# One more unit in three f16 terms, and results and stores taken tile by tile at the end of a metaformer layer

**Profiler page.** One profiled execution on the slowest core, in us unless ns is written; L12 is line 12 of the kernel. 1 busy time (PEld: TensorE's weight loads), 2 busy tenths in 40 slices (PEclk: granted clock), 3 DMA queues, 4 the chain that ended last, 5 costly groups with the idle time before them and its releaser, 6 DMA issues.

```text
span 262.4 us, 5940 instructions; the slowest of 8 cores (258.1 to 262.4 us)
## 1 busy us (share of the span) xinstructions
PE 232.8 (89%) x2240; PEld 162.7 (62%) x2240; DVE 200.1 (76%) x540; ACT 189.6 (72%) x298; POOL 174.9 (67%) x148
## 2 busy tenths in 40 slices
PE   1539897999979999999999999999999999999772
PEld 0427455788846677678776777788789554442230
DVE  3769887959899979878788888777458898999102
ACT  2066761666879788989999898999855686667850
POOL 1154957755069879997989879899967001292892
PEclk9999999999999999999999999999999999999999
DMA  5999999200000000340000700007003300003036
GB/s 130 226 280 271 268 202 174 38 0 2 0 0 2 2 0 5 50 75 0 2 0 7 118 0 2 2 4 121 2 2 61 63 0 0 2 1 120 2 120 240
DMA packets 13678, 17.03 MB, mean 65 GB/s; under 512 B 3441, under 2 KB 12786, under 8 KB 13650
## 3 DMA queue, kind: packets, MB, share of 16 engines
q1 hardware_dynamic: 11392, 13.44, 20.9%
q0 software_dynamic: 2112, 3.15, 7.4%
q10 hardware_dynamic: 146, 0.07, 0.1%
HBM read 10.36 MB, written 3.15 MB: 51 GB/s over the span
## 4 chain that ended last, share of the span: by engine, by line
PE 71%; DVE 13%; DMA 5%; issue 3%; SPq 3%; ACT 2%; POOL 1%; DVEq 0%; ACTq 0%; POOLq 0%
PE ps L627 9%; PE ps L734 8%; PE ps L572 7%; PE ps L657 6%; PE ps L662 6%; PE ps L660 6%; PE ps L664 6%; DMA wide<-in_x 5%; PE ps L611 5%; PE ps L768 3%; PE ps L583 3%; PE ps L759 3%; DVE mxp L1312 2%; PE ps L545 2%; PE ps L602 2%
## 5 line engine op out<-in xcount | busy, mean ns | idle before, releaser
L1651 POOL TENSOR_TENSOR pool<-pool 128x1024 f16<-128x1024 f32 x46 | 100.1, 2202 | 14.7 <-ACT pool L1001 14.4
L1307 DVE TENSOR_REDUCE mxp<-ps 128x1 f32<-128x512 f32 x96 | 64.5, 690 | 11.3 <-PE ps L572 9.4
L1001 ACT ACTIVATE pool<-ps 128x1024 f32<-128x1024 f32 x56 | 56.9, 1030 | 1.7 <-PE ps L627 1.7
L997 ACT ACTIVATE pool<-ps 128x1024 f16<-128x1024 f32 x46 | 47.4, 1029 | 12.9 <-PE ps L627 12.9
L660 PE MATMUL ps<-vs,pool 128*128 128x97 f16 x368 | 52.8, 206 | 0.4 <-DVEq L1236 0.4
L662 PE MATMUL ps<-vs,pool 128*128 128x96 f16 x368 | 52.7, 207 | 0.0
L664 PE MATMUL ps<-vs,pool 128*128 128x97 f16 x368 | 52.6, 206 | 0.0
L1039 ACT ACTIVATE pool<-ps,gelu_scale 128x512 f32<-128x512 f32 x48 | 30.9, 692 | 13.5 <-PE ps L759 13.5
L662 PEld LDWEIGHTS ps<-vs,pool 128*128 128x128 f16 x368 | 35.8, 97 | 6.8
L660 PEld LDWEIGHTS ps<-vs,pool 128*128 128x128 f16 x368 | 35.5, 97 | 5.8 <-issue 0.9
L572 PE MATMUL ps<-ks,qs 96*128 96x512 bf16 x96 | 36.5, 382 | 0.9 <-DVE mxp L1307 0.8
(11 more groups left out here) (181 smaller groups left out, 466.1 us busy)
## 6 DMA issues: line engine op xcount, KB each, us to landing
xtok<-in_xtok SPq DMA_DIRECT2D x7, 768.0 KB, 14.4
xtok<-shift_row POOLq DMA_DIRECT2D x4, 768.0 KB, 6.7
wide<-in_x SPq DMA_DIRECT2D x8, 192.0 KB, 14.0
out<-xtok SPq DMA_DIRECT2D x2, 768.0 KB, 3.8
out<-xtok SPq DMA_DIRECT2D x3, 384.0 KB, 3.1
xtok<-in_xtok SPq DMA_DIRECT2D x4, 192.0 KB, 4.4
wp_raw<-in_w_proj_t SPq DMA_DIRECT2D x1, 576.0 KB, 8.6
fc_raw<-in_fc_t SPq DMA_DIRECT2D x3, 192.0 KB, 9.6
```

Source lines behind the costliest of these rows:

```text
L997: act.activation(p_hi[:, i % RING, :].rearrange("p (h n) -> p h n", h=KPU), scores, ACT.Exp, scale=SCALE).then_inc(high_act, 1)
L1001: act.activation(p32[:, i % RING, :].rearrange("p (h n) -> p h n", h=KPU), scores, ACT.Exp, scale=SCALE).then_inc(exp_done, 1)
L1307: v.tensor_reduce(mxp[:, t, c:c + 1], ps[:, MAX_BANKS[n % 2], :], AX.X, ALU.max).then_inc(mx_free, 1)
L1651: g.tensor_tensor(p_lo[:, i % RING, :], p32[:, i % RING, :], p_hi[:, i % RING, :], ALU.subtract).then_inc(low_pool, 1)
```

**Old kernel.**

| what | value |
|---|---|
| time, median of 3 runs | 262.72 us (262.48 to 263.27) |
| profiled execution: its time, and the span of its slowest core | 264.16 us, 262.4 us |
| TensorE busy | 232.8 us (89%) |
| VectorE, ScalarE, GpSimd busy | 200.1, 189.6, 174.9 us |
| one exponential of a unit (ScalarE) | 1.02 us |
| GpSimd idle ahead of the low part at 197.24 us | 1.34 us |
| VectorE idle ahead of its copy of the turned input at 198.34 us, which TensorE's turn ends | 0.70 us |
| GpSimd, last group of results: four spreads, four additions | 3.25 us from 250.65, 3.85 us from 253.86 |

**Task.**

```python
# attention over all positions of one image, on 96 of 384 channels
attn = softmax(einsum('bcn,bcm->bnm', q, k) * scale, axis=-1)
out = einsum('bcn,bmn->bcm', v, attn)
xm = relu(concatenate([out, x_skip], axis=1))
y = bn(einsum('oc,bchw->bohw', w_proj, xm))
x = x + y
# feed-forward of kron-factored weights (1536 x 384) on normalised tokens
t = to_tokens(x)
h = gelu(layernorm(t) @ kron(c_fc_1, c_fc_2).T)
t = t + h @ kron(c_proj_1, c_proj_2).T
```

**Change tried.** Unit 12 of the last group leaves `FULL` and is done in three terms. GpSimd's additions no longer stand behind all four spreads of a group, each stands behind the next tile's spread. The stores of groups 1 and 2 are cut smaller and ordered anew: nine where there were seven.

```diff
-FULL = ((14,), (6, 12, 14), (6, 12, 14), (6, 12, 14))
+FULL = ((14,), (6, 12, 14), (6, 12, 14), (6, 14))
...
             sp.wait_ge(out_pool, TPC)
             store(0, TPC)
+            sp.wait_ge(out_pool, TPC + TPC // 2)
+            store(TPC, TPC // 2)
             sp.wait_ge(out_pool, 2 * TPC)
-            store(TPC, TPC)
-            sp.wait_ge(out_dve, 1)
-            store((NG - 1) * TPC, 1)
-            sp.wait_ge(out_pool, 2 * TPC + TPC // 2)
-            store(2 * TPC, TPC // 2)
+            store(TPC + TPC // 2, TPC // 2)
+            sp.wait_ge(out_pool, 2 * TPC + 1)
+            store(2 * TPC, 1)
+            sp.wait_ge(out_pool, 2 * TPC + 2)
+            store(2 * TPC + 1, 1)
             sp.wait_ge(out_dve, 2)
-            store((NG - 1) * TPC + 1, 1)
+            store((NG - 1) * TPC, TPC // 2)
+            sp.wait_ge(out_pool, 2 * TPC + 3)
+            store(2 * TPC + 2, 1)
             sp.wait_ge(out_dve, TPC)
             store((NG - 1) * TPC + 2, TPC // 2)
             sp.wait_ge(out_pool, 3 * TPC)
-            store(2 * TPC + TPC // 2, TPC // 2)
-            sp.wait_ge(stored, 16 * 7)
+            store(2 * TPC + 3, 1)
+            sp.wait_ge(stored, 16 * 9)
...
-                for t in range(TPC):
-                    g.tensor_tensor(spread[:, t, :].rearrange("p (a b) -> p a b", b=DB), p2_row[:, :].rearrange("p (a b) -> p a b", b=DB),
-                                    ztok[:, q % 2, t, :].unsqueeze(2).to_broadcast([P, DR, DB]), ALU.mult).then_inc(spread_pool, 1)
-                for t in range(TPC):
-                    g.wait_ge(spread_pool, q * TPC + t + 1)
-                    g.tensor_tensor(xtok[:, q, t, :], spread[:, t, :], xtok[:, q, t, :], ALU.add).then_inc(out_pool, 1)
+                for t in range(TPC + 1):
+                    if t < TPC:
+                        g.tensor_tensor(spread[:, t, :].rearrange("p (a b) -> p a b", b=DB), p2_row[:, :].rearrange("p (a b) -> p a b", b=DB),
+                                        ztok[:, q % 2, t, :].unsqueeze(2).to_broadcast([P, DR, DB]), ALU.mult).then_inc(spread_pool, 1)
+                    if t >= 1:
+                        g.wait_ge(spread_pool, q * TPC + t)
+                        g.tensor_tensor(xtok[:, q, t - 1, :], spread[:, t - 1, :], xtok[:, q, t - 1, :],
+                                        ALU.add).then_inc(out_pool, 1)
```

**After the run.** Run time went down by 0.58%.

The changed kernel took 261.64 us (median of six runs, 260.68 at the lowest), the kernel before 262.75 us. The ratio is 0.9942, with a 95% interval from 0.9922 to 0.9963. Two of the six runs, 274.2 and 274.9 us, in which the cores of one die had a lower granted clock, are in that median and left out of the ratio; the median of the other four is 261.38 us. The ratio stands for a gain of 1.5 us (1.0 to 2.0). The profiled execution took 261.69 us; its slowest core, core 5, had a span of 259.9 us, against 262.4 us on core 4 before.

What follows compares the result with a forecast made beforehand. TensorE was taken to set the pace at the change and the stores to bound the end. TensorE's 0.7 us shift plus 0.4 us at the stores gave 1.1 us, so 261.6 us, range 260.8 to 262.7.

Steps and rivals of the forecast that it cites:

- Unit 12 is paced by TensorE and gives back 0.7 us: Unit 12 of the last group on TensorE: three terms instead of f32 products give back about 0.7 us of 1.76 us.
- GpSimd and ScalarE pay the price in idle time: Ahead of unit 12: ScalarE's added 1.02 us exponential and GpSimd's added 2.1 us low part finish before TensorE asks.
- The rival, that GpSimd's added 2.1 us would hold TensorE back: Low parts on GpSimd: the added 2.1 us, less 0.7 and 0.4 us saved, gives a slower kernel, 263.7 us.
- The shift reaches the end whole: After unit 12: VectorE's copy, idle for 0.70 us before, the feed-forward stage and the end all start 0.7 us earlier.
- The stores are what is bound at the end, and with two tiles fewer they give 0.4 us: Last stores at about 370 GB/s: six tiles remain instead of eight, 3.2 us instead of 4.25 us, adding 0.4 us gain.
- Interleaving leaves GpSimd's total as it is: GpSimd's additions at the end: interleaving leaves its total unchanged; the new order lets two tiles of group 2 leave before 256.

**Why the prediction was right.**

The kernel became faster for two reasons that add up. TensorE, which paces the last group, is through with unit 12 0.70 us sooner, and that shift reaches VectorE's first result whole; and the last block of stores has six tiles instead of eight, which ends the data 0.42 us and the span 0.49 us sooner against that result. From a fixed instruction ahead of both to the end of the span that is 1.19 us in the mean of the cores.

The forecast was 261.6 us, faster by 1.1 us. The medians of all runs are 1.1 us apart, too (261.64 against 262.75 us), but that they agree to a tenth is luck: by the ratio of 0.9942 the gain is 1.5 us, with an interval from 1.0 to 2.0 us. The mechanism is confirmed by the stretches, not by the median.

- *Unit 12 is paced by TensorE and gives back 0.7 us.* This is the larger cause, and it held: the unit went from 1.76 to 1.05 us, and with nothing but the unit in three terms the time from unit 6 of the last group to VectorE's first result fell from 75.93 to 75.23 us on every core, 0.9959 in the time of the kernel. 24 f16 products start 43.5 ns apart, 16 f32 products 110 ns apart: more instructions, less time. The Trainium skill, page "TensorE: Matmul & The Clock Gate", section "Wait — 56ns, not 53.3ns?", gives the start-to-start time of a warm matmul as its columns over 2.4 GHz plus about 2.5 ns; for 97 columns that is an estimate of 42.9 ns, and the trace agrees with its 43.5 ns (two of three products have 97 columns, the third 96), at a granted clock of 1.00 (2.4 GHz) in that stretch.
- *GpSimd and ScalarE pay the price in idle time.* Held: GpSimd lost its gaps (1.68 us to nothing, 1.34 to 0.68 us) and had the low part ready near 190.9 us on the core where TensorE took it at 193.80 us. ScalarE, which had been idle for 0.38 and 0.97 us ahead of two of its next exponentials, was idle for nothing and 0.55 us. The rival, that GpSimd's added 2.1 us would hold TensorE back, needed a backlog larger than the 2.9 us that were left.
- *The shift reaches the end whole.* Held, with nothing to spare on VectorE. Its copy of the turned input behind unit 12 had 0.70 us of idle time before it, and the forecast took from that that it would start 0.7 us sooner. It did, by 0.71 us, and on each core the idle time was then gone: the copy starts right behind the reduction ahead of it. What a still shorter unit 12 would bring was not tried; that VectorE would then hold the chain back is a reading of these rows. Behind it, from VectorE's split of group 0 to its first result took 52.50 to 52.54 us on every core of every kernel, with the f32 unit or without.
- *The stores are what is bound at the end, and with two tiles fewer they give 0.4 us.* Held: the last packet ended 0.42 us sooner against VectorE's first result, and the span's end 0.49 us sooner in the mean of the cores; with additions and stores changed alone it was 0.49 us too. The other 0.07 us lie behind the last packet, where the cores of one kernel differ by more than 0.3 us. The gain is the difference of two larger terms, as the forecast had it: two tiles (0.39 MB) at 366 GB/s take 1.07 us, and 0.68 us of that are lost again, because the queue now waits for two of VectorE's tiles before the block begins (2.14 us behind VectorE's first result instead of 1.46 us). With the two early stores moved behind VectorE's, sizes as in the change and two tiles more in the last block, the end came 1.07 us later. The block of the kernel before was read from the coarse row as 256.8 to 261.1 us; in finer slices it is 256.97 to 261.27 us, and the error of the two bounds cancels in the sum.
- *Interleaving leaves GpSimd's total as it is.* Held: the last addition was done 2.21 us behind VectorE's first result, before 2.20 us. The forecast named the new order as what lets two tiles leave early and didn't say which part of it does. The stores' order does it. With the additions back in blocks and the new stores kept, the last packet ended 5.51 us behind VectorE's first result, against 5.49 us; with the old stores and interleaved additions it ended at 5.91 us, as before the change.

**What to carry to other kernels.**

Where a tuned kernel ends on stores, look at the last unbroken block of DMA traffic: it ends sooner if more volume has left before it, and later if it begins later. A queue that waits in order for one engine's tile while another engine's tiles lie ready gives volume away; joining two tiles into one store delays the start, here by 0.68 us. Early stores of group 2 together with a first store of VectorE's first tile alone might keep both gains; that was not tried. A choice between few f32 products and more f16 products is made unit by unit, by which engine is waiting there: TensorE's 0.7 us were bought here with 1 us of ScalarE and 2 us of GpSimd, which cost nothing, as the added low part was ready 2.9 us before TensorE took it. When the cores' spans scatter by more than the change is worth, measure it from a fixed instruction just ahead of the change to a fixed one behind it.

**What the runs showed that I had not expected.**

From ScalarE's first exponential of an ordinary unit on, the cores run as if by one clock. From it to the start of unit 6 of the last group took 105.02 to 105.05 us on each of the 56 cores profiled (eight for each of seven kernels), and the first exponential itself began anywhere from 69.92 to 75.01 us. So nearly all the scatter between cores comes before it. That first exponential on core 4 of the kernel before, the slowest there, and on core 7 of the kernel with unit 12 alone in three terms, the earliest seen:

```profile
74.54 1.02 ACT L997 ACTIVATE pool<-ps 128x1024 f16<-128x1024 f32 x1 [1.84 <-PE ps L627]
```

```profile
69.92 1.02 ACT L997 ACTIVATE pool<-ps 128x1024 f16<-128x1024 f32 x1 [1.84 <-PE ps L627]
```

They are 4.62 us apart, and unit 6 of the last group started at 179.58 and 174.94 us, 4.64 us apart. A lower granted clock does not explain the later one. The stretch from 40 to 60 us in windows, the same two cores (busy us and instructions of PE, PEld, DVE, ACT, POOL; then granted clock, DMA share, GB/s):

```profile
40.00:60.00 20.00, 18.02 (x102) 14.49 (x101) 15.72 (x70) 11.06 (x31) 13.21 (x22) 1.00 0.38 63
```

```profile
40.00:60.00 20.00, 17.51 (x120) 14.52 (x119) 17.12 (x71) 13.45 (x37) 14.20 (x26) 0.83 0.35 60
```

The core that was 4.6 us ahead had the lower granted clock, 0.83 in the mean: 1.2 GHz from 40.39 to 47.22 us, after TensorE had been busy for 3.04 of the 4.39 us before, and 2.4 GHz in the rest. The late core had 2.4 GHz throughout. The early one was nevertheless further on in its work (120 matmuls against 102 in that stretch). So between these two the clock isn't what makes a core late. What does was not tested; on the late core TensorE waited 6.3 us for the loads of the input, on the early one 3.7 us.
